# A planned, batch-by-batch end of the two recurrence layers, a reordered second attention, and mask rows made by GpSimd

## The diff under test

The batches of the second half finish as two separate streams, "two" and "three", by new lists of stages for each engine and each layer, with one more stage each ("fine"). The first q and k of the attention are projected in turn (q0 k0, q1 k1), and TensorE's wait for the whole of x moves from before step 0 to step 1. In the second attention only V of batch 0 is projected early, that of batches 1 to 3 in steps 2, 3 and 6; the product with V stands after the first key score of a step rather than after the second; the output of batch 2 lies in steps 15 to 18; the last batch is normalised group by group ("dg"): one matmul with den_pick spreads the denominators, VectorE inverts 128x256 and multiplies, and four output matmuls of a group are added up in banks 2 and 3. The stacks of the second attention have 8 slots rather than 6. The mask rows are made by one GpSimd operation ahead of the projections rather than by two of VectorE at the start of each attention. A table load of ScalarE (Sqrt) is placed ahead of the end lists. The last batch is stored in two parts.

```diff
-PV_AT = ((1, 3), (1,))
+PV_AT = ({1: (0, 1), 3: (2, 3)}, {0: (0, 1)})
-SLOTS = 6
+STACK_SLOTS = (6, 8)
-PE_END = (["last"] + ["first"] + ["last"] + ["first"] + ["last"] + ["begin"] + ["last"] * 7 + ["begin"] * 2 +
-    ["last"] * 2 + ["begin"] + ["last"] * 2 + ["begin"] + ["last"] * 4)
+PE_END = ("two three first two three first two three two three two begin three two begin two three begin begin "
+          "three two two two three three three",
+          "two three first two three first two three two three two three begin two three two begin begin three begin "
+          "two two two three three three begin")
...                                   # DVE_END, ACT_END likewise
         def early_v(at):
-            return range(0 if at == 0 else BATCH)
+            return range(at)
...
+            tail = {15: [("sum", 2)], 16: [("den", 2, 0), ("den", 2, 1)], 17: [("o", 2, 0, 0), ("o", 2, 0, 1)],
+                    18: [("o", 2, 1, 0), ("o", 2, 1, 1)]}
+            last = [("dg", k - ATT_STEPS)] if 0 <= k - ATT_STEPS < GROUPS else []
...
+            values = {2: 1, 3: 2, 6: 3}
+            late = [("v", values[k], 0, t) for t in range(2) if k in values]
...
# TensorE
-                first, last = in_turn(finish(ly, 0), finish(ly, 1)), in_turn(finish(ly, 2), finish(ly, 3))
+                first = in_turn(finish(ly, 0, False), finish(ly, 1, False))
-                run(PE_END, first=first, last=last, begin=begin)
+                run(PE_END[ly], first=first, two=finish(ly, 2, True), three=finish(ly, 3, True), begin=begin)
-                pe.wait_ge(s.x_out, BATCH * (at + 1))      # before step 0; now at k == 1
+                    def spread_group(g1):
+                        pe.wait_ge(s.o_kept, G0 + GROUPS * (BATCH - 1) + g1 + 1)
+                        bank = use("dg", g1)
+                        mm(PS[:, bank, 0:SEQ], K("den_pick"), O[:, (BATCH - 1) % 2, g1], start=True, stop=True)\
+                            .then_inc(s.ring_ready, 1)
+                    def output_group(g1):
+                        if g1 == 0:
+                            pe.wait_ge(s.max_ready, unit(1, ATT_STEPS, 0))
+                        pe.wait_ge(s.last_on, g1 + 1)
+                        for c in range(CH):
+                            last = mm(PS[:, 2 + c, 0:SEQ], A("o", g1, DIM, c * P, P), O[:, (BATCH - 1) % 2, g1],
+                                      start=g1 == 0, stop=g1 == GROUPS - 1)
# VectorE
-                v.tensor_scalar(mask_floats, mask_view(at), 0, MASKED, ALU.not_equal, ALU.mult).then_inc(s.aug_half, 1)
-                dve.wait_ge(s.aug_half, at + 1)
-                v.tensor_scalar(mask_floats, mask_floats, MASKED, None, ALU.subtract).then_inc(s.aug_ready, 1)
+                def normalise_group(g1):
+                    o = O[:, (BATCH - 1) % 2, g1]
+                    bank, free = ready("dg", g1)
...
+                    v.reciprocal(rden[:, :], PS[:, bank, 0:SEQ]).then_inc(free, 1)
+                    wait_read(dve, at, "dg", g1)
+                    v.tensor_tensor(o, o, rden[:, :], ALU.mult).then_inc(s.last_on, 1)
# GpSimd, ahead of its part of the projections
+                pool.wait_ge(s.ld_mask, 32 * (ly + 1))
+                gp.tensor_scalar(mask_floats, mask_view(ly), 0, -MASKED, ALU.is_equal, ALU.mult).then_inc(s.aug_ready, 1)
```

More of the change, by code:

```diff
@@ L274, in run @@
         def run(order, **stages):
-            for name in order:
+            for name in order.split():
                 next(stages[name])
@@ L335, in fill @@
             if i == 0:
-                return [("q", b + 1, g)] if more and g < 2 else []
-            rows = {0: [(old >= 0, ("sum", old)), (more, ("k", b + 1, 0, 0))],
-                    1: [(old >= 0, ("den", old, 0)), (old >= 0, ("den", old, 1)), (more, ("k", b + 1, 1, 0))],
+                return []
+            tail = {15: [("sum", 2)], 16: [("den", 2, 0), ("den", 2, 1)], 17: [("o", 2, 0, 0), ("o", 2, 0, 1)],
+                    18: [("o", 2, 1, 0), ("o", 2, 1, 1)]}
+            last = [("dg", k - ATT_STEPS)] if 0 <= k - ATT_STEPS < GROUPS else []
+            if k >= ATT_STEPS:
+                return tail.get(k, []) + last
+            rows = {0: [(old >= 0, ("sum", old)), (more, ("q", b + 1, 0)), (more, ("k", b + 1, 0, 0))],
+                    1: [(old >= 0, ("den", old, 0)), (old >= 0, ("den", old, 1)), (more, ("q", b + 1, 1)),
+                        (more, ("k", b + 1, 1, 0))],
                     2: [(old >= 0, ("o", old, 0, 0)), (old >= 0, ("o", old, 0, 1))],
                     3: [(old >= 0, ("o", old, 1, 0)), (old >= 0, ("o", old, 1, 1))]}
-            return [piece for due, piece in rows[g] if due]
+            values = {2: 1, 3: 2, 6: 3}
+            late = [("v", values[k], 0, t) for t in range(2) if k in values]
+            return [piece for due, piece in rows[g] if due] + late + tail.get(k, [])
         def pieces(at, k, i):
@@ L369, in build @@
                             ends += [piece[:3]]
-                after = {STEPS - 2: [("sum", BATCH - 1)], STEPS - 1: [("o", BATCH - 1, 0), ("o", BATCH - 1, 1)]}.get(k, [])
+                after = []
                 if at == 0:
+                    after += {STEPS - 2: [("sum", BATCH - 1)], STEPS - 1: [("o", BATCH - 1, 0), ("o", BATCH - 1, 1)]}.get(k, [])
                     after += {YMS_STEP: [("yms", 0)], YRS_STEP: [("yrs", 0)],
@@ L555, in _ @@
                     sp.dma_start(wr[:, wcut[2]:], d["w1"][:, wcut[2]:]).then_inc(s.ld_w1c, 16)
[L556 to L559, removed]
+            wait_read(sp, 1, "o", 2, 1)
+            store(sp, 2)
+            for c in range(CH):
+                n = CH * (HALVES - 1) + c
+                sp.wait_ge(s.last_kept, c + 1)
+                sp.dma_start(d["out"][:, n, SEQ:HT], X[:, n, SEQ:HT]).then_inc(s.out_done, 16)
+            sp.wait_ge(s.out_done, 16 * (BATCH + 1))
         @block.tensor
@@ L841, in attention @@
                     project_q(0, c)
-                yield
-                for c in range(CH):
+                    yield
                     for i in range(len(srcs)):
@@ L961, in sum_denominators @@
                         last.then_inc(s.ring_ready, 1)
-                    piece = dict(m=maxima_to_rows, sum=sum_denominators,
+                    def spread_group(g1):
[7 more added lines that the diff above has]
+                        pe.wait_ge(s.last_on, g1 + 1)
+                        for c in range(CH):
+                            last = mm(PS[:, 2 + c, 0:SEQ], A("o", g1, DIM, c * P, P), O[:, (BATCH - 1) % 2, g1],
+                                      start=g1 == 0, stop=g1 == GROUPS - 1)
+                            if g1 == GROUPS - 1:
+                                last.then_inc(s.last_out, 1)
+                    piece = dict(m=maxima_to_rows, sum=sum_denominators, dg=spread_group,
                                  den=spread_denominators, o=output, q=project_q, k=project_k, v=project_v)
+                    if k == 1:
+                        pe.wait_ge(s.x_out, BATCH * (at + 1))
                     if 1 <= k <= ATT_STEPS and (k - 1) % UNIT_STEPS == 0:
@@ L968, in attention @@
                         query_score(i)
+                        due = pieces(at, k, i)
                         key_score(k - 3, i)
[L970 to L973, removed]
+                        if due and due[0][0] == "m":
+                            maxima_to_rows(due.pop(0)[1])
+                        for kt in PV_AT[at].get(i, ()):
+                            probs_times_v(k - 4, kt)
+                        for name, *which in due:
                             piece[name](*which)
+                        if at == 1 and i == KT - 1 and ATT_STEPS < k < ATT_STEPS + GROUPS:
+                            output_group(k - ATT_STEPS - 1)
+                        if at == 1 and i == KT - 1 and k == ATT_STEPS + GROUPS - 1:
+                            output_group(GROUPS - 1)
                         if at == 0 and k == STEPS - 1 and i == 1:
                             hidden(0, (3,))
-                    if k == STEPS - 2:
+                    if at == 0 and k == STEPS - 2:
                         sum_denominators(BATCH - 1)
-                    if k == STEPS - 1:
+                    if at == 0 and k == STEPS - 1:
                         for c in range(CH):
@@ L1221, in finish @@
                 for i, name in enumerate(("f_k", "f_r")):
+                    if fine and i == 1:
+                        yield
                     for c in range(CH):
@@ L1255, in rwkv @@
                     v.tensor_scalar(qb[:, :], acol(0, "q_b", 0, CH), 1.0 / HD, None, ALU.mult).then_inc(s.qb_ready, 1)
-                run(DVE_END, first=first, last=last, begin=begin)
+                run(DVE_END[ly], first=first, two=finish(ly, 2, True), three=finish(ly, 3, True), begin=begin)
             def attention(at):
@@ L1364, in attention @@
                         maximum(2)
+                        if has(at, k, "sum"):
+                            split_inverse(old)
```

(57 more changed lines are left out.)

94 lines of the change are left out of this document (46 added, 48 removed).

## What the kernel has to compute

```python
# recurrence layer (twice)
out = scan(step, s0, (r, k, v, w))             # state s = k v^T + w * s, per head
og  = group_norm(out) * gn_w + gn_b
x1  = x + (og * g) @ Wo.T
xc  = layer_norm(x1)
sx2 = shifted(xc) - xc
rr  = sigmoid((xc + sx2 * f_r) @ Wfr.T)
kk  = square(relu((xc + sx2 * f_k) @ Wfk.T))
x   = x1 + rr * (kk @ Wfv.T)
# second attention, 16 heads of 16, keys = context, queries = x
Q, K, V = x @ Wq.T, a @ Wk.T, a @ Wv.T         # a = layer_norm(context)
scores  = where(mask, Q K^T * scale, -inf)
out     = softmax(scores) @ V
return x + tanh(gate) * (out @ Wo.T)
```

## Where the time went without the edit

| what | before |
|---|---|
| median of three runs | 754.26 us |
| profiled execution, its own time | 752.92 us |
| profiled execution, span of its trace | 750.8 us |
| busy PE / PEld / DVE / ACT / POOL | 629.2 / 390.0 / 460.6 / 292.3 / 214.4 us |
| PE busy, 150 to 200 us (end of the first recurrence layer) | 38.58 of 50 us, granted clock 0.84 |
| PE busy, 700 to 751 us (end of the second attention) | 37.45 of 51 us, granted clock 0.93 |
| chain that ended last, by engine | PE 59%, DVE 32%, issue 3%, ACT 3%, DMA 2% |

### Profiler output for the unedited kernel

How to read it: one execution, slowest core, us unless ns; L and a number is a source line. 1 busy time by engine, 2 the same in 40 slices (tenths; PEclk the granted TensorE clock), 3 DMA queues, 4 the chain that set the end, 5 groups by cost and what they waited for, 6 DMA issues and landing times.

```text
span 750.8 us, 9372 instructions
## 1 busy us (share of the span) xinstructions
PE 629.2 (84%) x3688; PEld 390.0 (52%) x3688; DVE 460.6 (61%) x585; ACT 292.3 (39%) x427; POOL 214.4 (29%) x247
## 2 busy tenths in 40 slices
PE   5798897688769899888798997988976989778776
PEld 2344445456535556454566773444454667445444
DVE  3527869966555676767234448088799656546653
ACT  2322141132515766547436433412312343466450
POOL 1142844330112222211124326038453210222000
PEclk9899998989788999999889999999988899889999
DMA  9500000000765655530000031000000013556600
GB/s 333 242 1 0 1 0 1 1 0 5 190 136 132 184 129 129 128 65 3 1 1 1 0 121 62 0 1 0 1 1 0 1 39 92 131 138 164 142 17 29
DMA packets 15970, 49.23 MB, mean 66 GB/s; under 512 B 2556, under 2 KB 7294, under 8 KB 13344
## 3 DMA queue, kind: packets, MB, share of 16 engines
q1 hardware_dynamic: 15928, 48.65, 24.0%
HBM read 31.47 MB, written 16.96 MB: 65 GB/s over the span
## 4 chain that ended last, share of the span: by engine, by line
PE 59%; DVE 32%; issue 3%; ACT 3%; DMA 2%; SPq 0%; POOL 0%; DVEq 0%; ACTq 0%
DVE mx L1342 6%; PE PS L713 6%; PE PS L916 5%; PE PS L568 5%; PE PS L569 5%; PE PS L930 4%; DVE PS L1152 4%; PE PS L872 3%; PE PS L834 3%; PE PS L630 3%; PE PS L897 3%; PE PS L824 2%; DVE xaP L1167 2%; DVE xm L1122 2%; DVE sx L1167 2%
## 5 line engine op out<-in xcount | busy, mean ns | idle before, releaser
L1342 DVE TENSOR_REDUCE mx<-PS 128x2 f32<-128x1024 f32 (+1 forms) x96 | 117.3, 1222 | 68.3 <-PE PS L872 42.1
L1628 ACT ACTIVATE probs<-PS 128x1024 f32<-128x1024 f32 x96 | 98.3, 1024 | 85.5 <-PE PS L897 85.1
L916 PE MATMUL PS<-probs,vp 128*32 128x256 f32 x768 | 54.9, 407 | 0.0
L687 PE MATMUL PS<-vhi,sel 128*128 128x512 f32 x64 | 37.8, 590 | 17.9 <-DVE xc L1167 5.2
L1763 POOL TENSOR_TENSOR xm<-xm,xaP 128x1024 f32<-128x1024 f32 x20 | 44.2, 2227 | 26.5 <-DVE xm L1122 26.5
L1833 POOL CAST mxs<-mx 128x8 fp32r<-128x8 f32 x32 | 6.2, 193 | 158.2 <-DVE mx L1342 158.2
L1152 DVE TENSOR_TENSOR PS<-PS,kS 128x512 f32<-128x512 f32 x64 | 43.5, 686 | 8.8 <-PE PS L690 8.7
L897 PE MATMUL PS<-stacks 51*128 51x256 f32 x384 | 42.1, 299 | 7.0 <-ACT probs L1628 6.5
L872 PE MATMUL PS<-stacks 49*128 49x512 f32 x128 | 33.5, 519 | 16.1 <-DVE mx L1342 15.6
L1771 POOL TENSOR_TENSOR sq<-sq,rr 128x512 f32<-128x512 f32 x16 | 20.4, 1276 | 79.9 <-DVE sq L1167 79.9
L897 PEld LDWEIGHTS PS<-stacks 51*128 51x128 f32 x384 | 35.5, 199 | 13.7 <-ACT probs L1628 9.4
(11 more groups left out here) (199 smaller groups left out, 1357.5 us busy)
## 6 DMA issues: line engine op xcount, KB each, us to landing
stacks<-planes SPq DMA_DIRECT2D x16, 576.0 KB
planes<-split SPq DMA_DIRECT2D x8, 768.0 KB, 3.8
stacks<-planes SPq DMA_DIRECT2D x16, 384.0 KB
planes<-split SPq DMA_DIRECT2D x8, 512.0 KB, 2.9
wa<-in_wa SPq DMA_DIRECT2D x1, 3328.0 KB, 21.7
wr<-in_w SPq DMA_DIRECT2D x3, 1024.0 KB, 6.3
planes<-split SPq DMA_DIRECT2D x24, 128.0 KB, 2.8
planes<-split SPq DMA_DIRECT2D x8, 256.0 KB, 3.9
```

Source lines behind the costliest of these rows:

```text
L687: mm(PS[:, bank, :], R("spread", j), vhi[:, n], start=True, stop=False)
L916: last = mm(PS[32 * h:32 * h + 32, 4, (G % 2) * SEQ:(G % 2 + 1) * SEQ], vp[:, place, block + kt, head * VW:head * VW + 32], probs[:, G % 2 ...
L1342: v.tensor_reduce(out, got, AX_X, ALU.max).then_inc(s.max_ready, 1)
L1628: a(probs[:, G % 2, kk, t].rearrange("p e i q -> p e (i q)"), PS[:, 0:2, :], ACT.Exp)\
```

## Timing with the edit

The kernel now needs 3.5% less time.

The changed kernel takes 726.47 us (median of four runs, 725.96 to 732.23) against 754.63 us (median of four), 28 us less, where 16 us had been forecast; the fast end of the forecast range was 729 us. The ratio of the means of the runs is 0.9649, with a 95% interval of 0.9591 to 0.9707: faster by 3.5%. The profiled execution took 725.96 us, its span is 723.9 us.

The account below looks back on a forecast made before the run. The prediction saw the chain running through TensorE with short visits to VectorE. Gains of 8 + 5 + 3 + 1 = 17 us from 754.3 gave about 737; it said 738 us, range 729 to 748.

Parts of the forecast that it names:

- The first layer's end: End of the first recurrence layer: the same end as the second layer's without the V; 3 us gained.
- The second layer's end: End of the second recurrence layer: better interleaving, less V and no mask work on VectorE; 5 us gained.
- The projection of V for batches 1 to 3: End of the second recurrence layer: three quarters of the early V, 2.7 of 3.65 us, leave the path.
- V would partly come back in the attention's steps: Second attention: the V time taken off the layer's end partly returns in steps 2, 3 and 6.
- the block of 48 matmuls: End of the second recurrence layer: this block of 10.64 us, which waits for both batches, is broken up.
- The mask: End of the second recurrence layer: the mask costs 0.61 us there, counted within the 5 us gain.
- GpSimd's wait for the mask's load: Before GpSimd's first additions: taken as hidden, because TensorE works on the small projections first.
- The tail of the second attention: After the last steps: last product with V starts near 733.2 rather than 735.07, end at about 738.4; 8 us counted.
- The second attention's steps: Second attention: moving the product with V within the step gives about 1 us over the whole attention.

## Review

### Why the prediction was right in direction and wrong in size

**The outcome and its main cause.** The kernel became 28 us faster (ratio 0.9649), not 16. The main cause is the planned order at the ends of the two recurrence layers, with VectorE's mask rows and most of V out of the way. These ends took 48.3 and 46.7 us from the scan to the first maximum and take 36.3 and 38.4 us now. With the old order of these ends put back alone, they took 44.1 and 43.8 us and the kernel 744.1 us (ratio 0.9865), so the order is worth 13 us in the ends and 16 us in the whole. About 3 us of that whole lie in stretches that the order does not touch and are not explained.

**The first layer's end, forecast at 3 us, gave 12.0.** This is the step that failed most. The sum took it as the same end as the second layer's, without the V; there TensorE was busy for 41.24 of 50 us at a granted clock of 0.99. But the first layer was in another state: its clock was 0.89 from the scan to the first maximum, and TensorE was idle for 10.4 of 48.3 us. The whole change took away 7.8 us of waits and the 4.2 us by which the same 207 matmuls had been slower (37.9 against 33.7 us busy). The fk and fr matmuls of batches 2 and 3 (two of the last three projections) had come after a wait of 3.8 us and begun at a granted clock of 0.50; they went from 10.2 to 7.3 us. By parts, the order gave 7.8 us (4.9 us of waits, 3.0 us of busy time), the mask rows on GpSimd 2.3 us (read in the old order), and the rest of the change 1.9 us, nearly all of it the later wait for the whole of x. The profile before had shown the clock of 0.84 and 38.58 of 50 us busy for 150 to 200 us; the sum had no term for it.

**The second layer's end, forecast at 5 us, gave 8.4.** The projection of V for batches 1 to 3, which moved out of this end, was undersized: a row of sixteen matmuls (3.65 us) was taken for all of V, while there were 32 in the stretch, 7.6 us busy. Three quarters of that are 5.7 us. With V of all batches put back before the attention, the end grew by 5.2 us and the kernel took 736.1 us (ratio 0.9762). The forecast also priced V and the order as separate terms, and they pay mostly together. Without VectorE's mask rows this end took 45.4 us in the old order; V moved out alone (with the later wait for x) made it 43.8 us, the new order alone (with the same wait) 43.5 us, both together 38.4 us. The forecast that V would partly come back in the attention's steps found no support: without V in them the steps were no shorter (87.4 against 83.9 us), though at a granted clock of 0.82 against 0.96, which hides what V itself costs there.

**The claim that the block of 48 matmuls at the end of that layer would be broken up was wrong.** These are the last three projections of batches 2 and 3. They are one block of 10.63 us after and 10.64 before; it starts 8.4 us earlier after the scan's end, and that is the whole gain.

**The mask.** Its removal from VectorE was read as 0.61 us for the second layer's end. Made by GpSimd alone in the kernel before, it shortened the ends by 2.3 and 1.3 us, while the whole did not change (753.1 us, ratio 0.9994). Put back on VectorE in the changed kernel it cost 3.0 and 1.2 us in the ends, and the whole took 734.9 us (ratio 0.9763). Its worth depends on the order around it: in the new order it would stand behind the last batch. That GpSimd's wait for the mask's load would be hidden was right as far as the stretch shows: it waited 5.6 us and worked 3.64 us at the start of the second layer, and the stretch got no longer (378.9 against 381.5 us).

**The tail of the second attention, forecast at 8 us, gave 4.6.** One half of this step held: from the last product with V to the last output matmul the time fell from 12.6 to 5.2 us, which is what its terms add up to (1.0, 1.3, 1.8 and 1.1 us). The other half failed: the sum let this product start 9.5 us after the last maximum, right at the end of the last exponentials, and it started 13.9 us after it. In the changed kernel batch 2's output and the groups' small pieces lie among the last steps: from the last maximum to the end of the last exponentials it takes 11.7 us instead of 9.5, and then the last of batch 2's output and the third group's pieces stand ahead of the product. Where the clock was higher in this stretch (0.96 to 0.97 rather than 0.89, in the variants with the same tail) it took 20.9 to 21.0 us, 6.1 or 6.2 less than before; so the size is 4.6 to 6.2 us.

**The second attention's steps, forecast 1 us faster, were 2.0 us slower.** The product with V moved, the stacks (TensorE's operands for the scores, brought by transfers) got two more slots and TensorE got three V's more, but the chain now ran through the loads of the stacks, 10.6 to 11.2 us for two steps. With a third of the bytes loaded for the last four of the eight units, these steps fell from 42.4 to 37.7 us, and the loads left the chain. With the load ordered ahead of the small maxima rows all steps took 108.9 us, 25 more, and the kernel 749.8 us. The prediction had priced the steps by the engines alone and had left the transfers out. Which part of the change put the loads on the chain was not isolated.

**What stays open.** Some 4 us of the gain lie in stretches that the change hardly touches (1.3 and 2.6 us); with the same code the longer of them differed as much among the variants (378.9 to 382.3 us), so they are not shown to be the change's. The tail was not tried alone, what the changes of the second attention are worth together was not measured apart from it, and the clock of the second attention (0.82 to 0.96 in variants that differ little) was observed and not controlled.

### What to carry to other kernels

Read each stage's own clock and idle time before transferring a term from one stage to its twin: where TensorE waits and then runs slowly, an order that shortens the wait is paid twice. Count all instructions of a group before pricing what is moved, and ask whether its place in the order is one where it fills a wait or one where it makes one. When the engines of a loop get faster, look at its transfers next, and keep small, urgent ones ahead of large ones in a queue.

### What the runs showed of the hardware

- A wait of 3.8 us of TensorE was followed by 32 matmuls of 128x256 in 10.2 us, the first 3.1 us of them at a granted clock of 0.50 (1.2 GHz); with a wait of 0.9 us the same took 7.3 us, at 1.00 (2.4 GHz). With waits of 2.6 and 2.4 us, they took 9.1 and 9.0 us, the first 3.5 us at 0.50.
- A small transfer (two issues of 4 KB) landed 1.7 us after its issue alone and 4.2 to 5.3 us after it when it followed a load of the stacks (768 KB in two issues).
- GpSimd made the 128x1024 mask rows in 3.64 us in one operation; VectorE's two took 1.27 and 0.69 us from int32 and 0.69 and 0.69 us from uint8.
- A table load of ScalarE took 1.28 us, and the next activation began 0.02 us later (171.11 to 172.41 us before). The Trainium skill, in "ScalarE: Activation LUTs", section "What ACT_TABLE_LOAD costs", gives about 1283 ns for the load itself; the trace agrees with that. The same section adds about 1380 ns of drain to a switch, of which these rows show nothing. In the changed kernel this load lies ahead of the stage, at 163.5 us. It was not tried alone; with the old order it won nothing ahead of the block of the last projections (29.5 us from the scan's end with and without it).
